# Rotary keys in a cross-attention loop: products with cosine and sine from the bank, another order on four engines

## The chip, the cores and the metric

The kernel runs on one core of a Trainium2 chip. The metric is device time in microseconds (us) from start to end of one execution, here the median of several runs. The core has five engines that run their own instruction streams and meet only at semaphores: TensorE (PE in the rows, with its weight loads as PEld), VectorE (DVE), ScalarE (ACT), GpSimd (POOL) and SyncE (SP), whose queue issues all the DMAs of this kernel. Each engine works its instructions in the order in which they were written.

## The reference

Two layers, each a cross-attention with a gated residual and a feed-forward part with a gated residual, over x of 2 x 256 x 128 with a context of 2 x 512 x 128. The change touches the attention of the first layer alone:

```python
lat = layer_norm(latents, ln_lat_g, ln_lat_b)        # latents: layernorm of x
ctx = layer_norm(context, ln_ctx_g, ln_ctx_b)
q = (lat @ Wq).reshape(b, n, HEADS, DHEAD).transpose(0, 2, 1, 3)     # 16 heads of 64
kv = ctx @ Wkv
k, v = jnp.split(kv, 2, axis=-1)
...
k = apply_rope(k, cos[None, None], sin[None, None])  # [x1*cos - x2*sin, x2*cos + x1*sin]
attn = jnp.einsum('bhnd,bhsd->bhns', q, k) * DHEAD ** (-0.5)
attn = jnp.clip(attn, -11.0, 11.0)
attn = jax.nn.softmax(attn, axis=-1)
out = jnp.einsum('bhns,bhsd->bhnd', attn, v)
return out.transpose(0, 2, 1, 3).reshape(b, n, INNER) @ Wo + bo
```

After it come the experts (16, two per step), three rounds of slot attention with a gated recurrent cell, and a last feed-forward part.

## The kernel before

The first attention works on eight pairs p of heads and two batch entries b. Matrix products that must be precise are made of three products of high and low parts: a tile is rounded into its high part (k_hi, q_hi, w_hi, written by ScalarE) and the difference is its low part (k_lo, q_lo, w_lo). All the tiles named here have 128 partitions.

For one pair and one b these steps are made:

- `keys(p, b)` on TensorE fills a bank with the keys (bank bR for b = 0, bK for b = 1) from the weights' high and low parts; `queries(p)` fills bK with the queries of both b.
- The rotation. ScalarE copies the keys to keyT (`k_copy`, semaphore k_cp). SyncE's queue sends keyT to swapT with neighbouring partitions swapped (`swap_halves`, two DMAs, semaphore k_sw). VectorE's `rotate` then multiplies keyT by the cosine and swapT by the signed sine, and adds them into ksum: three operations of 128 x 512. ScalarE makes k_hi (`k_high`), GpSimd k_lo (`k_low`, semaphore k_l). GpSimd also makes w_lo (`w_low`), VectorE q_lo (`q_low`).
- `scores(p, b)` on TensorE: 24 products into the four banks bS. ScalarE takes the exponential in two halves into ex[b] (`exps`), VectorE limits each half in place (`clip`, semaphore clip_s).
- `weighted(p, b)` on TensorE: 64 small products of ex[b] with the values vals[b] into the single bank bV (the last of all into bR). It waits for both halves of `clip`, for the values' DMA (`stage_values`) and for the division that empties bV (nrm_s).
- `divide(p, b)` on VectorE: a reciprocal and a product from bV into otok[b]. Its product waits for `o_tr` to reach n - 1 with n = 2 * p + b + 1, that is, for the transpose of the output just before this one.
- `turn_o(p, b)` on TensorE transposes otok[b] into bT and counts o_tr up; `o_copy` on VectorE copies bT to oT.

The order is written out by hand, one body for each engine (`pe_body`, `act_body`, `dve_body`, `sp_body`, GpSimd's `pool_body`), with the work of neighbouring pairs interleaved: TensorE's body for pair p also makes the queries of p + 1 and the keys of p + 2. The bodies of the first and of the last two pairs are written apart; those of pairs 1 to 5 are a loop on TensorE, ScalarE and VectorE. SyncE's queue loads the weights of the first three expert steps during pairs 0 to 2, in two halves and biases each, among the swaps and the values. Behind the loop TensorE projects the outputs of both b with `wo` (`project`), and VectorE adds the residual and the statistics of the next norm.

Of the kernel before, what the change touches and what calls it, by code (L numbers as in the profile page):

```python
# [12 lines left out]
P = 128  # L13
# [60 lines left out]
def flamingo_kernel(nc, x_in, ctx_in, vec_in, wkq_in, wv_in, rope_in, wo_in, small_in, bo_in, downb_in,  # L74
                    wexp_in, bexp_in, out):
    stack = ExitStack()
    with stack:
# [168 lines left out]
        def bank(name, n=1):  # L246
# [23 lines left out]
        k_ps, k_cp, rope_m, k_sum, k_h, k_l, q_ps, q_h, q_l = (sem(n) for n in (  # L270
            "k_ps", "k_cp", "rope_m", "k_sum", "k_h", "k_l", "q_ps", "q_h", "q_l"))
# [71 lines left out]
        def _(sp):  # L343
# [38 lines left out]
            def sp_body(p, first=False, ahead=2, experts=None):  # L382

                if ahead:
                    swap_halves(p + 1, 1)
                if not first:
                    stage_values(p, 1)
                if experts is not None:
                    load_weights(experts, 0)
                    load_biases(experts)  # L390
                if ahead >= 2:
                    swap_halves(p + 2, 0)
                if experts is not None:
                    load_weights(experts, 1)
                if ahead:
                    stage_values(p + 1, 0)
# [11 lines left out]
            for b in range(B):  # L408
                stage_values(0, b)

# [26 lines left out]
        def _(pool):  # L437
# [30 lines left out]
            def k_low(p, b):  # L468
                pool.wait_ge(k_h, 2 * p + b + 1)
                pool.tensor_tensor(out=k_lo[b][:, :], in0=ksum[b][:, :], in1=k_hi[b][:, :].bitcast(F32),  # L470
                                   op=ALU.subtract).then_inc(k_l, 1)

            def w_low(p):
                pool.wait_ge(w_h, p + 1)
                pool.tensor_tensor(out=w_lo[:, :], in0=wkq[:, bass.ds(p * 2 * P, 2 * P)], in1=w_hi[:, :].bitcast(F32),  # L475
                                   op=ALU.subtract).then_inc(w_l, 1)
# [14 lines left out]
            def pool_body(p, last=False):  # L491

                if not last:
                    w_low(p + 2)
                k_low(p + 1, 0)
                k_low(p + 1, 1)

            with pool.Fori(0, PAIRS - 2) as p:
                pool_body(p)
            pool_body(PAIRS - 2, last=True)  # L500

# [63 lines left out]
        def _(act):  # L565
# [15 lines left out]
            def k_copy(p, b):  # L581
                n = 2 * p + b
                act.wait_ge(k_ps, n + 1)
                need(act, k_sum, n - 1)
                nc.scalar.activation(keyT[b][:, :], kbank[b][:, :], ACT.Copy).then_inc(k_cp, 1)

# [5 lines left out]
            k_copy(0, 0)  # L592
# [6 lines left out]
            def k_high(p, b):  # L599
                act.wait_ge(k_sum, 2 * p + b + 1)  # L600
                need(act, sc_ps, 2 * (2 * p - 2 + b) + 2)
                nc.scalar.activation(k_hi[b][:, :], ksum[b][:, :], ACT.Copy).then_inc(k_h, 1)  # L602
# [24 lines left out]
            k_copy(0, 1)  # L627
# [10 lines left out]
            k_copy(1, 0)  # L638
# [3 lines left out]

            def act_body(p, first=False, ahead=2):
# [23 lines left out]
            act_body(PAIRS - 1, ahead=0)  # L667

# [195 lines left out]
        def _(dve):  # L864
# [68 lines left out]
            def rotate(p, b):  # L933
                n = 2 * p + b + 1
                dve.wait_ge(k_sw[b], 2 * 16 * (p + 1))
                v.tensor_tensor(out=keyT[b][:, :], in0=keyT[b][:, :], in1=rope[:, 0:M], op=ALU.mult).then_inc(rope_m, 1)  # L936
                v.tensor_tensor(out=swapT[b][:, :], in0=swapT[b][:, :], in1=rope[:, M:2 * M],
                                op=ALU.mult).then_inc(rope_m, 1)
                dve.wait_ge(rope_m, 2 * n)
                need(dve, k_l, n - 2)  # L940
                v.tensor_tensor(out=ksum[b][:, :], in0=keyT[b][:, :], in1=swapT[b][:, :], op=ALU.add).then_inc(k_sum, 1)  # L941
# [28 lines left out]

            def o_copy(p, b):
                dve.wait_ge(o_tr, 2 * p + b + 1)
                v.tensor_copy(oT[:, bass.ds(p * T + b * S, S)], bT[:, 0:S]).then_inc(oT_s, 1)
# [27 lines left out]
            rotate(0, 0)  # L1001
            for i in (2, 3, 6, 7):
                v_copy(i)
            q_low(0, bT)
            for i in (10, 11):
                v_copy(i)
            rotate(0, 1)
            for i in (14, 15):
                v_copy(i)
            def dve_body(p, first=False, ahead=2):  # L1010
                if not first:
                    divide(p - 1, 0)
                if ahead:
                    rotate(p + 1, 0)
                clip(p, 0)
                if not first:
                    o_copy(p - 1, 0)
                    divide(p - 1, 1)
                if ahead:
                    rotate(p + 1, 1)  # L1020
                clip(p, 1, (0,))
                if ahead:
                    q_low(p + 1)
                if not first:
                    o_copy(p - 1, 1)
                clip(p, 1, (1,))

# [5 lines left out]
            for b in range(B):  # L1033
                divide(PAIRS - 1, b, (bV, bR)[b])
                o_copy(PAIRS - 1, b)
# [235 lines left out]
        def _(pe):  # L1271
# [25 lines left out]
            def keys(p, b):  # L1297
                pe.wait_ge(w_l, p + 1)
                if b:
                    need(pe, q_l, p)  # L1300
                else:
                    need(pe, k_cp, 2 * p - 1)
# [78 lines left out]
            def pe_body(p, first=False, ahead=2):  # L1381
                scores(p, 0)
                if not first:
                    turn_o(p - 1, 0)
                    weighted(p - 1, 1)
                if ahead:
                    queries(p + 1)
                scores(p, 1)
                if not first:
                    turn_o(p - 1, 1)  # L1390
                if ahead >= 2:
                    keys(p + 2, 0)
                weighted(p, 0)
# [10 lines left out]
            pe.wait_ge(k_cp, 2 * PAIRS - 1)  # L1404
# [340 lines left out]
```

## Time and profile before

| what | value |
| --- | --- |
| time before, median of 3 runs (lowest to highest) | 276.39 us (276.18 to 276.64) |
| the profiled execution's own time, and its span | 275.6 us, 273.8 us |
| busy share of the span: TensorE, weight loads, VectorE | 84%, 63%, 72% |
| ScalarE, GpSimd | 48%, 28% |
| chain that ended last, shares of the span | PE 58%, DVE 21%, ACT 7%, issue 6%, DMA 4% |
| first scores of the attention to the last weighted sums | 31.5 us to 116.4 us of the span |

The busy shares are means over stages with different limits, so the stage that the change touches is read by itself: the chain of waits in order of time tells which engine ended last there, a table by pair tells how long each pair took and how full each engine was, and the timelines tell in which order the instructions met.

### The profile page before, as it was taken

What the parts mean: (1) busy time and instruction counts of PE and PEld (TensorE: products, weight loads), DVE (VectorE), ACT (ScalarE), POOL (GpSimd) and SP (SyncE); (2) the same over time, 40 slices, a digit from 0 to 9 for tenths busy, and PEclk for the clock granted to TensorE, in tenths of its full rate; (3) what the DMA queues carried; (4) which work ended last, traced back from release to release, by engine and by line L of the source; (5) the groups of instructions that cost most, each with busy time, mean ns of one, the idle gap of its engine ahead of it and who ended that gap; (6) DMA issues with size and microseconds to landing.
All of it is one profiled execution on the core that took longest, in us unless ns stands there. A gap on an engine that the chain in (4) does not pass through costs nothing.

```text
span 273.8 us, 6332 instructions
## 1 busy us (share of the span) xinstructions
PE 229.3 (84%) x2296; PEld 172.4 (63%) x2296; DVE 198.4 (72%) x451; ACT 132.4 (48%) x279; POOL 75.6 (28%) x101
## 2 busy tenths in 40 slices
PE   0489979898999999998665999999769879889654
PEld 0268768677787889986223356556558768678434
DVE  3986977889999997525899757767375467466682
ACT  2457666675657747204411245444334656646512
POOL 3675151421515442002643023533231020020020
PEclk9999999999999999999965899999999999999967
DMA  6715389979132132105999418000000000000001
GB/s 197 313 40 212 114 241 286 300 268 287 66 139 96 58 118 80 41 2 198 310 300 301 122 35 271 2 0 2 0 0 1 2 1 0 0 0 0 0 0 38
DMA packets 10626, 30.42 MB, mean 111 GB/s; under 512 B 1632, under 2 KB 2416, under 8 KB 10480
## 3 DMA queue, kind: packets, MB, share of 16 engines
q1 hardware_dynamic: 10608, 30.18, 34.1%
q8 instruction: 11, 0.18, 0.3%
q14 instruction: 7, 0.06, 0.1%
HBM read 21.46 MB, written 0.26 MB: 79 GB/s over the span
## 4 chain that ended last, share of the span: by engine, by line
PE 58%; DVE 21%; ACT 7%; issue 6%; DMA 4%; SPq 2%; POOL 1%; DVEq 0%; ACTq 0%; POOLq 0%
PE bS L1273 26%; PE bV L1273 14%; PE bK L1273 7%; PE bR L1273 4%; DMA swapT<-keyT 3%; DVE work L1079 2%; DVE top L1077 2%; ACT e L793 2%; PE bT L1378 2%; PE bT L1273 2%; PE bT L1539 2%; DMA x_t<-in_x 1%; DVE nmx L1168 1%; PE bS L1547 1%; DVE vs L1177 1%
## 5 line engine op out<-in xcount | busy, mean ns | idle before, releaser
L624 ACT ACTIVATE ex<-bS 128x1024 f32<-128x1024 f32 x32 | 31.9, 1026 | 10.3 <-PE bS L1273 10.2
L1273 PEld LDWEIGHTS bV<-vals,ex 128*64 128x64 f32 x960 | 29.2, 138 | 3.7 <-issue 3.7
L1273 PE MATMUL bV<-vals,ex 128*64 128x65 f32 x960 | 31.3, 223 | 0.0
L958 DVE TENSOR_SCALAR ex<-ex 128x1024 f32<-128x1024 f32 x32 | 28.2, 901 | 2.7 <-ACT ex L624 2.7
L470 POOL TENSOR_TENSOR k_lo<-ksum,k_hi 128x512 fp32r<-128x512 f32 x16 | 22.9, 1430 | 24.3 <-ACT k_hi L602 24.3
L539 POOL TENSOR_TENSOR ps_t<-onehot,sighalf 128x128 f32 (+1 forms) x32 | 16.3, 540 | 36.7 <-PE bS L1547 28.8
L1273 PE MATMUL bS<-wexp,xin 128*64 128x512 f32 x64 | 21.0, 669 | 0.5 <-ACT xin L728 0.5
L1273 PE MATMUL bS<-q_hi,k_hi 64*128 64x256 f32 x128 | 20.1, 304 | 0.5 <-issue 0.5
L1273 PE MATMUL bS<-q_hi,k_lo 64*128 64x256 f32 x128 | 18.5, 279 | 0.0
L1273 PE MATMUL bS<-q_lo,k_hi 64*128 64x256 f32 x128 | 18.4, 278 | 0.0
L793 ACT ACTIVATE e<-bS,nmx 128x256 f32<-128x256 f32 x24 | 11.1, 471 | 11.5 <-DVE nmx L1168 11.5
L936 DVE TENSOR_TENSOR keyT<-keyT,rope 128x512 f32<-128x512 f32 x16 | 13.2, 825 | 4.5 <-DMA swapT<-keyT 4.5
L507 POOL TENSOR_TENSOR xr<-xve,mhalf 128x2 f32<-128x2 f32 x6 | 4.3, 710 | 43.0 <-DVE xve L1041 43.0
L1273 PEld LDWEIGHTS bS<-q_hi,k_hi 64*128 64x128 f32 x128 | 12.4, 185 | 5.7 <-issue 5.2
L475 POOL TENSOR_TENSOR w_lo<-wkq,w_hi 128x256 fp32r<-128x256 f32 x7 | 6.6, 940 | 32.4 <-ACT w_hi L612 32.3
L558 POOL TENSOR_TENSOR rr<-ms,mhalf 128x2 f32<-128x2 f32 x6 | 4.5, 745 | 37.8 <-DVE ms L1150 37.8
L1273 PE MATMUL bS<-vs,e 128*128 128x129 f32 x96 | 13.3, 281 | 1.6 <-DVE vs L1177 1.6
L1273 PEld LDWEIGHTS bS<-vs,e 128*128 128x128 f32 x96 | 11.9, 191 | 2.9 <-DVE vs L1177 2.8
L602 ACT ACTIVATE k_hi<-ksum 128x512 fp32r<-128x512 f32 x16 | 10.2, 636 | 7.1 <-DVE ksum L941 6.8
L941 DVE TENSOR_TENSOR ksum<-keyT,swapT 128x512 f32<-128x512 f32 x16 | 12.4, 772 | 1.0
L1273 PE MATMUL bV<-wexp,hTs 128*64 128x128 f32 x128 | 12.6, 279 | 0.0
L1273 PEld LDWEIGHTS bS<-q_lo,k_hi 64*128 64x128 f32 x128 | 12.6, 187 | 0.0
(304 smaller groups left out, 568.3 us busy)
## 6 DMA issues: line engine op xcount, KB each, us to landing
wexp<-in_wexp SPq DMA_DIRECT2D x16, 768.0 KB, 6.6
vals<-v_sb SPq DMA_DIRECT2D x16, 260.0 KB, 2.4
swapT<-keyT SPq DMA_DIRECT2D x32, 128.0 KB, 2.1
wexp<-in_bexp SPq DMA_DIRECT2D x16, 256.0 KB, 7.7
small<-in_small SPq DMA_DIRECT2D x1, 1160.0 KB, 5.3
wkq<-in_wkq SPq DMA_DIRECT2D x1, 896.0 KB, 7.8
ctx_t<-in_ctx SPq DMA_DIRECT2D x2, 256.0 KB, 3.9
wv<-in_wv SPq DMA_DIRECT2D x1, 512.0 KB, 4.9
```

Source lines behind the costliest of these rows:

```text
L470: pool.tensor_tensor(out=k_lo[b][:, :], in0=ksum[b][:, :], in1=k_hi[b][:, :].bitcast(F32), op=ALU.subtract).then_inc(k_l, 1)
L475: pool.tensor_tensor(out=w_lo[:, :], in0=wkq[:, bass.ds(p * 2 * P, 2 * P)], in1=w_hi[:, :].bitcast(F32), op=ALU.subtract).then_inc(w_l, 1)
L539: ins = pool.tensor_tensor(out=ps_t[:, t * P:(t + 1) * P].rearrange("p (e c) -> p e c", e=2), in0=onehot[:, bass.ds(j * P + t * E * CAP, P ...
L602: nc.scalar.activation(k_hi[b][:, :], ksum[b][:, :], ACT.Copy).then_inc(k_h, 1)
L624: nc.scalar.activation(ex[b][:, d * 4 * S:(d + 1) * 4 * S], bS[d][:, :], ACT.Exp, scale=ATT_SCALE).then_inc(exp_s, 1)
L793: nc.scalar.activation(e1[b][:, m * S:(m + 1) * S], work1[b][:, m * S:(m + 1) * S], ACT.Exp, scale=-1.0, bias=nmx[b][:, m:m + 1], accum_ou ...
L936: v.tensor_tensor(out=keyT[b][:, :], in0=keyT[b][:, :], in1=rope[:, 0:M], op=ALU.mult).then_inc(rope_m, 1)
L941: v.tensor_tensor(out=ksum[b][:, :], in0=keyT[b][:, :], in1=swapT[b][:, :], op=ALU.add).then_inc(k_sum, 1)
L958: v.tensor_scalar(out=part, in0=part, scalar1=EXP_HI, scalar2=EXP_LO, op0=ALU.min, op1=ALU.max).then_inc(clip_s, 1)
L1077: v.max(out=top8[:, :], in_=src[:, :]).then_inc(pick_s, 1)
L1079: v.match_replace(out=work[:, :], in_to_replace=top8[:, :], in_values=src[:, :], imm_value=-1.0)\
L1273: return nc.tensor.matmul(o, a, b, start=start, stop=stop)
```

## The change

1. The tiles keyT and ksum go. A tile prod[b] of 128 x 1024 holds both products: VectorE's new `times_rope` multiplies the bank, read twice through a broadcast, by cosine and sine in one operation of 128 x 1024. ScalarE's `k_copy` goes.
2. The DMAs of `swap_halves` move the sine product instead of the raw keys; the sign of the sine changes places for that (the vector V_SIGN). VectorE's `add_swapped` adds what arrives to the cosine product, in place: ksum is now the first half of prod.
3. `k_low`, and `w_low` from pair 2 on, move from GpSimd to VectorE; GpSimd's loop goes.
4. `o_copy` moves from VectorE to ScalarE.
5. The bodies of TensorE, ScalarE, VectorE and SyncE are written in another order. `divide` gets one more wait, on the division before it.

```diff
-        keyT = [sb(f"keyT{b}", M) for b in range(B)]
+        prod = [sb(f"prod{b}", 2 * M) for b in range(B)]
...
-        ksum = [sb(f"ksum{b}", M) for b in range(B)]
+        ksum = [prod[b][:, 0:M] for b in range(B)]
...
             def swap_halves(p, b):
-                sp.wait_ge(k_cp, 2 * p + b + 1)
+                sp.wait_ge(rope_m, 2 * p + b + 1)
                 for c in range(2):
-                    sp.dma_start(swapT[b][c::2, :], keyT[b][1 - c::2, :]).then_inc(k_sw[b], 16)
+                    sp.dma_start(swapT[b][c::2, :], prod[b][1 - c::2, M:2 * M]).then_inc(k_sw[b], 16)
...
             def sp_body(p, first=False, ahead=2, experts=None):
-                if ahead:
-                    swap_halves(p + 1, 1)
                 if not first:
                     stage_values(p, 1)
                 if experts is not None:
                     load_weights(experts, 0)
                     load_biases(experts)
+                if ahead:
+                    stage_values(p + 1, 0)
                 if ahead >= 2:
                     swap_halves(p + 2, 0)
+                    swap_halves(p + 2, 1)
                 if experts is not None:
                     load_weights(experts, 1)
-                if ahead:
-                    stage_values(p + 1, 0)
...
             def act_body(p, first=False, ahead=2):
-                if ahead:
-                    k_copy(p + 1, 1)
                 exps(p, 0)
-                if first:
+                exps(p, 1, (0,))
+                if ahead >= 2:
                     w_high(p + 2)
                 if ahead:
+                    q_high(p + 1)
                     k_high(p + 1, 0)
-                if ahead >= 2 and not first:
-                    w_high(p + 2)
-                exps(p, 1, (0,))
-                if ahead:
-                    q_high(p + 1)
+                if not first:
+                    o_copy(p - 1, 0)
                 exps(p, 1, (1,))
-                if ahead >= 2:
-                    k_copy(p + 2, 0)
+                if not first:
+                    o_copy(p - 1, 1)
                 if ahead:
                     k_high(p + 1, 1)
...
-            def rotate(p, b):
-                n = 2 * p + b + 1
+            def times_rope(p, b):
+                dve.wait_ge(k_ps, 2 * p + b + 1)
+                need(dve, k_l, 2 * p + b - 1)
+                v.tensor_tensor(out=prod[b][:, :].rearrange("p (n m) -> p n m", n=2),
+                                in0=kbank[b][:, :].unsqueeze(1).broadcast_to([P, 2, M]),
+                                in1=rope[:, :].rearrange("p (n m) -> p n m", n=2), op=ALU.mult).then_inc(rope_m, 1)
+
+            def add_swapped(p, b):
                 dve.wait_ge(k_sw[b], 2 * 16 * (p + 1))
-                v.tensor_tensor(out=keyT[b][:, :], in0=keyT[b][:, :], in1=rope[:, 0:M], op=ALU.mult).then_inc(rope_m, 1)
-                v.tensor_tensor(out=swapT[b][:, :], in0=swapT[b][:, :], in1=rope[:, M:2 * M],
-                                op=ALU.mult).then_inc(rope_m, 1)
...
+                dve.wait_ge(rope_m, 2 * p + b + 1)
+                v.tensor_tensor(out=ksum[b], in0=ksum[b], in1=swapT[b][:, :], op=ALU.add).then_inc(k_sum, 1)
...
             def divide(p, b, bank_=bV):
                 n = 2 * p + b + 1
+                need(dve, nrm_s, n - 1)
                 dve.wait_ge(av_ps, n)
                 o = bank_[:, 0:4 * (DH + 1)].rearrange("p (g d) -> p g d", d=DH + 1)
                 v.reciprocal(rd[:, :], o[:, :, DH]).then_inc(rcp_s, 1)
...
                 need(dve, o_tr, n - 1)
...
             def queries(p, dst=bK):
-                pe.wait_ge(k_cp, 2 * p + 2)
+                if dst is bK:
+                    pe.wait_ge(rope_m, 2 * p + 2)
```

VectorE's body for a pair is now `clip(p, 0)` first half, `divide(p - 1, 1)`, `clip(p, 0)` second half, `add_swapped(p + 1, 0)`, `clip(p, 1)` first half, `w_low(p + 2)`, `q_low(p + 1)`, `k_low(p + 1, 0)`, `clip(p, 1)` second half, `divide(p, 0)`, `add_swapped(p + 1, 1)`, `times_rope(p + 2, 0)`, `k_low(p + 1, 1)`, `times_rope(p + 2, 1)`. TensorE's is `scores(p, 0)`, `weighted(p - 1, 1)`, `scores(p, 1)`, `queries(p + 1)`, `turn_o(p - 1, 0)`, `weighted(p, 0)`, `keys(p + 2, 0)`, `turn_o(p - 1, 1)`, `keys(p + 2, 1)`.

On TensorE, in the loop over pairs 1 to 5, this stood before between the scores of (p, 0) (last row of them first) and those of (p, 1); otok0 is the divided output of (p - 1, 0), bV receives `weighted(p - 1, 1)`, bK the queries:

```order
L1273 MATMUL bS1<-q_lo,k_hi0 128x256 x2
L1375 ISA
L1378 MATMUL bT<-ident,otok0 128x128 [waits oT_s,nrm_s]
L1378 MATMUL bT<-ident,otok0 128x128
L1356 ISA
L1357 REGISTER_ALU [waits clip_s]
L1273 MATMUL bV<-vals1,ex1 64x65 [waits nrm_s,v_st1]
L1273 MATMUL bV<-vals1,ex1 64x65 x31
L1307 ISA
L1273 MATMUL bK<-l_hi,w_hi 128x512 [waits k_cp]
```

In the changed loop the transpose of otok0 stands behind the scores of (p, 1) and the queries, directly ahead of `weighted(p, 0)`:

```order
L1276 MATMUL bS1<-q_lo,k_hi1 128x256 x2
L1310 ISA
L1276 MATMUL bK<-l_hi,w_hi 128x512 [waits rope_m]
L1276 MATMUL bK<-l_hi,w_lo 128x512
L1276 MATMUL bK<-l_lo,w_hi 128x512
L1381 MATMUL bT<-ident,otok0 128x128 [waits oT_s,nrm_s]
L1381 MATMUL bT<-ident,otok0 128x128
L1359 REGISTER_ALU
L1360 REGISTER_ALU [waits clip_s]
L1276 MATMUL bV<-vals0,ex0 64x65 [waits nrm_s,v_st0]
```

So `turn_o(p - 1, 0)` has moved back past one `weighted`, one `scores` and the queries.

On VectorE, in the same loop, this stood before around the division of (p - 1, 1), from the first half of `clip(p, 0)`:

```order
L958 TENSOR_SCALAR ex0<-ex0 128x1024 [waits exp_s]
L956 REGISTER_ALU
L958 TENSOR_SCALAR ex0<-ex0 128x1024 [waits exp_s]
L973 ISA [waits o_tr]
L973 COPY oT<-bT 128x256
L963 REGISTER_ALU
L965 RECIPROCAL rd<-bV 128x4 [waits av_ps]
L968 TENSOR_TENSOR otok1<-bV,rd 128x256 [waits o_tr,rcp_s]
```

And this stands there in the changed loop:

```order
L954 TENSOR_SCALAR ex0<-ex0 128x1024 [waits exp_s]
L71 ISA
L960 REGISTER_ALU [waits nrm_s]
L962 RECIPROCAL rd<-bV 128x4 [waits av_ps]
L965 TENSOR_TENSOR otok1<-bV,rd 128x256 [waits o_tr,rcp_s]
L952 REGISTER_ALU
L954 TENSOR_SCALAR ex0<-ex0 128x1024 [waits exp_s]
```

The division, with its wait for o_tr, now stands between the two halves of `clip(p, 0)`, where it stood behind both.

## Rows read from the trace of the kernel before

**Rows 1.** Chain of waits in order of time, one pair: start, duration (us), what.

```profile
86.75 1.63 PE bS L1273 x24
88.38 0.37 PE bT L1378 x2
88.75 2.02 PE bV L1273 x64
90.76 0.89 PE bK L1273 x3
...
93.65 0.07 issue
```

**Rows 2.** Stretches from one pair's first scores to the next's; columns in its first line.

```profile
core 0: us, PE busy (x) PEld busy (x) DVE busy (x) ACT busy (x) POOL busy (x), PEclk, DMA share, GB/s
31.50:41.27 9.77, 8.05 (x121) 6.41 (x121) 8.18 (x11) 6.42 (x10) 4.21 (x4) 1.00 0.75 227
41.27:52.94 11.67, 10.56 (x191) 8.72 (x190) 10.12 (x18) 7.14 (x10) 3.71 (x3) 1.00 0.96 288
52.94:65.02 12.08, 10.63 (x190) 8.73 (x189) 10.21 (x18) 7.03 (x10) 3.27 (x3) 1.00 0.85 275
...
86.75:97.59 10.84, 10.77 (x191) 8.74 (x191) 10.61 (x18) 7.02 (x10) 4.13 (x3) 1.00 0.27 99
```

**Rows 3.** TensorE's waits from 31.5 to 117 us: total, times, longest (us).

```profile
PE bK L1273 <- DVE q_lo L945: 3.7, 3, 1.4
```

**Rows 4.** VectorE's timeline in a pair: start, duration (us), line, operation, [idle before].

```profile
91.36 0.42 DVE L968 TENSOR_TENSOR otok<-bV,rd 128x256 f32<-128x256 f32 x1
91.70 0.68 DVE L936 TENSOR_TENSOR keyT<-keyT,rope 128x512 f32<-128x512 f32 x1
...
93.02 1.10 DVE L941 TENSOR_TENSOR ksum<-keyT,swapT 128x512 f32<-128x512 f32 x1
94.05 1.77 DVE L958 TENSOR_SCALAR ex<-ex 128x1024 f32<-128x1024 f32 x1
...
96.67 1.27 DVE L958 TENSOR_SCALAR ex<-ex 128x1024 f32<-128x1024 f32 x1
```

**Rows 5.** GpSimd's timeline in the same pair.

```profile
93.54 1.73 POOL L470 TENSOR_TENSOR k_lo<-ksum,k_hi 128x512 fp32r<-128x512 f32 x1
```

**Rows 6.** VectorE's timeline at three other places.

```profile
63.34 0.68 DVE L945 TENSOR_TENSOR q_lo<-bK,q_hi 128x512 fp32r<-128x512 f32 x1
63.94 0.41 DVE L973 COPY oT<-bT 128x256 f32 x1
...
104.57 0.69 DVE L958 TENSOR_SCALAR ex<-ex 128x1024 f32<-128x1024 f32 x1
105.17 0.68 DVE L945 TENSOR_TENSOR q_lo<-bK,q_hi 128x512 fp32r<-128x512 f32 x1
...
116.81 0.42 DVE L973 COPY oT<-bT 128x256 f32<-128x256 f32 x1 [1.58 <-PE bT L1378]
```

**Rows 7.** TensorE's timeline at three places.

```profile
20.35 0.47 PE L1273 MATMUL bT<-l_hi,w_hi 128*128 128x512 f32 x1 [0.78 <-ACT keyT L585]
...
64.17 0.47 PE L1273 MATMUL bK<-c_hi,w_hi 128*128 128x512 f32 x1 [1.16 <-DVE q_lo L945]
...
116.33 0.44 PE L1378 MATMUL bT<-ident,otok 128*128 128x128 f32 x2
```

**Rows 8.** Chain of waits in order of time: before the loop, two swaps, behind the loop.

```profile
30.76 0.69 DVE v_sb L950
...
34.41 2.44 DMA swapT<-keyT
...
50.68 4.88 DMA swapT<-keyT
...
121.19 0.89 PE bR L1273 x8
...
122.67 0.49 DVE xb L1049
```

More of the change, by code:

```diff
@@ L409, in _ @@
                 stage_values(0, b)
+            swap_halves(1, 1)
             sp.wait_ge(x_l, 1)
@@ L469, in k_low @@
                 pool.wait_ge(k_h, 2 * p + b + 1)
-                pool.tensor_tensor(out=k_lo[b][:, :], in0=ksum[b][:, :], in1=k_hi[b][:, :].bitcast(F32),
+                pool.tensor_tensor(out=k_lo[b][:, :], in0=ksum[b], in1=k_hi[b][:, :].bitcast(F32),
                                    op=ALU.subtract).then_inc(k_l, 1)
@@ L490, in _ @@
             k_low(0, 1)
[L491 to L500, printed above, removed]
             pool.wait_ge(k_l, 2 * PAIRS)
@@ L667, in _ @@
             act_body(PAIRS - 1, ahead=0)
+            o_copy(PAIRS - 1, 0)
+            o_copy(PAIRS - 1, 1)
             def h_turned(b):
@@ L1000, in _ @@
             dve.wait_ge(sin_s, 1)
-            rotate(0, 0)
-            for i in (2, 3, 6, 7):
+            times_rope(0, 0)
+            for i in (2, 3):
                 v_copy(i)
+            times_rope(0, 1)
+            for i in (6, 7):
+                v_copy(i)
+            add_swapped(0, 0)
             q_low(0, bT)
@@ L1006, in _ @@
                 v_copy(i)
-            rotate(0, 1)
+            add_swapped(0, 1)
+            times_rope(1, 0)
             for i in (14, 15):
                 v_copy(i)
+            times_rope(1, 1)
             def dve_body(p, first=False, ahead=2):
+                clip(p, 0, (0,))
                 if not first:
-                    divide(p - 1, 0)
+                    divide(p - 1, 1)
+                clip(p, 0, (1,))
                 if ahead:
[L1014 to L1020, printed above, removed]
+                    add_swapped(p + 1, 0)
                 clip(p, 1, (0,))
+                if ahead >= 2:
+                    w_low(p + 2)
                 if ahead:
                     q_low(p + 1)
-                if not first:
-                    o_copy(p - 1, 1)
+                    k_low(p + 1, 0)
                 clip(p, 1, (1,))
+                divide(p, 0)
+                if ahead:
+                    add_swapped(p + 1, 1)
+                if ahead >= 2:
+                    times_rope(p + 2, 0)
+                if ahead:
+                    k_low(p + 1, 1)
+                if ahead >= 2:
+                    times_rope(p + 2, 1)
             dve_body(0, first=True)
@@ L1032, in _ @@
             dve_body(PAIRS - 1, ahead=0)
-            for b in range(B):
-                divide(PAIRS - 1, b, (bV, bR)[b])
-                o_copy(PAIRS - 1, b)
+            divide(PAIRS - 1, 1, bR)
             def moments(src, b, u):
@@ L1300, in keys @@
                     need(pe, q_l, p)
-                else:
-                    need(pe, k_cp, 2 * p - 1)
+                need(pe, rope_m, 2 * p - 1 + b)
                 cols = slice(b * M, (b + 1) * M)
@@ L1383, in pe_body @@
                 if not first:
-                    turn_o(p - 1, 0)
                     weighted(p - 1, 1)
+                scores(p, 1)
                 if ahead:
                     queries(p + 1)
-                scores(p, 1)
+                if not first:
+                    turn_o(p - 1, 0)
+                weighted(p, 0)
+                if ahead >= 2:
+                    keys(p + 2, 0)
                 if not first:
                     turn_o(p - 1, 1)
-                if ahead >= 2:
-                    keys(p + 2, 0)
-                weighted(p, 0)
                 if ahead >= 2:
@@ L1716 @@
     cols += [np.broadcast_to(g, (D,)) for n in ("g_xattn", "g_ffn") for g in a[n]]
-    cols += [np.where(np.arange(P) % 2, 1, -1).astype(np.float32)]
+    cols += [np.where(np.arange(P) % 2, -1, 1).astype(np.float32)]
     vec = np.stack(cols, axis=1)
```

37 lines of the change are left out of this document (17 added, 20 removed).

## The prediction, made before the changed kernel was run

> **What bounds the kernel now.** I read the chain of waits first. From 31.5 to 116.4 us, the eight pairs of heads, nearly every piece of it is TensorE. [rows 1] is one pair of the full loop: scores 1.63 us, transpose 0.37, weighted sums 2.02, queries 0.89, and one gap of 0.07. The same three again and two `keys`, each like the queries, complete it. Without gaps a pair is 2 x 1.63 + 2 x 0.37 + 2 x 2.02 + 3 x 0.89 = 10.71 us. Then the table by pair [rows 2]: late pairs take 10.84 us, so TensorE has almost nothing to give there. The pairs at 41.27 and 52.94 take 11.67 and 12.08, and the first 9.77. The list of TensorE's waits names the reason: three waits for q_lo, 3.7 us in all [rows 3]. VectorE came late to q_lo since `rotate`, ahead of it, waited for swaps that took 4.88 us beside the expert weights, against 2.44 [rows 8].
>
> VectorE looks full as well, 10.61 of 10.84 us [rows 2], but part of that is stretching: at 94.05 a `clip` took 1.77 us where GpSimd's k_lo ran from 93.54 for 1.73 [rows 4, 5]; where GpSimd was silent it took 0.69 [rows 6]. Three operations of this pair are stretched, by 1.08, 0.58 and 0.41 us (1.10 against 0.69 for the sum): 2.07 us.
>
> **The change part by part.** Terms are against the profiled execution of 275.6 us (span 273.8); the median is 276.39, so I add 0.8 at the end.
>
> *VectorE's load.* A 512-wide operation starts 0.60 us after the one before it, whether it reads a bank or not (104.57 to 105.17; 63.34 to 63.94) [rows 6]. The trace has no operation like `times_rope`, 1024 wide from a bank. Below it is the `clip` of the same width, 0.69 us; above it four of the 256-wide otok that reads a bank through a broadcast, 4 x 0.42 = 1.68 [rows 4]. I take 2 x 0.60 = 1.2, by q_lo, which is the nearest row: two tensors, one of them a bank, one result per element. The Trainium skill (VectorE: DVE Perf Modes, "The TRN2 errata — SBUF-src ops pay a fixed extra latency per instruction") gives (N + 151) / 0.96 ns for such an operation, an estimate of 1.22 us here, which would leave the sum as it is. Out per pair: four products, 4 x 0.60, two oT copies, 2 x 0.41 [rows 6], and the 2.07 of stretching. In: two `times_rope`, 2.4, two `k_low`, 1.2, a `w_low` of half the width at 0.3 to 0.6. From 10.6 that makes 10.6 - 5.3 + 4.0 = 9.3 us, 1.4 below TensorE's 10.7. So it does not become the bound by its load.
>
> What the row shows here also meets a rule. VectorE counts as nearly full, and the Trainium skill (Perfetto Trace Analysis, "Optimizing Scalar/DVE Operations") says of a saturated VectorE to move work from it to ScalarE or GpSimd, while warning that GpSimd and VectorE share a read port. By the first half alone, with no stretching given back, the load would be 10.6 - 3.2 + 4.0 = 11.4 us, over TensorE's 10.7 and under the 12.00 found below, so that the sum would stay and VectorE's bound only be nearer. The stretched rows side with the warning.
>
> *The new order: a wait closes on itself.* `divide(p - 1, 1)` waits for o_tr to reach 2p - 1, which is `turn_o(p - 1, 0)`. That was harmless when the transpose stood right behind `scores(p, 0)`. Now it stands behind `scores(p, 1)` and the queries, and VectorE holds the second half of `clip(p, 0)`, queued behind that division, while TensorE's next item, `weighted(p, 0)`, needs both that clip and that division. With t = 0 at a pair's first scores, by [rows 1]: `weighted(p - 1, 1)` 1.63, `scores(p, 1)` 3.65, queries 5.28, `turn_o(p - 1, 0)` 6.17; its record is 0.44 long, to 6.61 [rows 7]. VectorE's step: +0.04 until it starts behind a transpose (116.33 + 0.44 to 116.81) [rows 6, 7], otok starts 6.65; +0.34 to the next start (91.36 to 91.70) [rows 4]; `clip` 0.69, to 7.68; +0.15 until TensorE starts behind VectorE (63.34 + 0.68 to 64.17) [rows 6, 7]. So `weighted(p, 0)` starts at 7.83 and not at 6.17 + 0.37 = 6.54: **1.29 us idle on TensorE per pair**, in pairs 1 to 7 (pair 0 has no division behind it). A pair of the loop then takes 10.71 + 1.29 = 12.00 us.
>
> Nothing else is later than that. From that clip, started at 7.0, VectorE has seven starts of 0.6 or less and is at the second division by 11.2, which waits for `turn_o(p - 1, 1)` at 11.1; then 0.4, 0.6, 1.2, 0.6 and 1.2 bring it to 15.1, that is 3.1 of the next pair; clip and reciprocal end at 3.95. It then idles to 6.65, 2.7 us. k_lo of (p, 1) is ready at about 2, needed at 3.65; `times_rope` frees bK at 3.1, needed at 5.28.
>
> *Swaps and SyncE's queue.* A swap is issued behind `times_rope(p + 2, 0)`, at 13.4; two issues of 0.5, then 2.44 to 4.88 us [rows 8], make 16.9 to 19.3; the sum that wants it comes at 12.0 + 7.6 = 19.6. It is hidden, the slowest by 0.3. The three q_lo waits go with that. In the queue `stage_values` and half of each expert load now stand around swaps that wait longer; the values asked for at 9.9 are wanted at 19.8, the weights only after the loop.
>
> *ScalarE* loses the copies and gets oT; at 7.02 of 10.84 busy [rows 2] it hides both.
>
> *Ahead of the loop.* The queries no longer wait 0.78 us for a key copy [rows 7]. The first scores wait for the last value copy on VectorE, which ended at 31.45 [rows 8]; one `add_swapped` and one `times_rope` (0.6 + 1.2) take the place of the three operations of `rotate` (3 x 0.6) ahead of it, and TensorE hands the values over 0.8 earlier. I put the start at 30.8: -0.7. Pair 0: scores of (0, 1) now wait directly for the first exponentials, some 0.3 us, but the q_lo wait, at most 1.4 [rows 3], goes: -1.1 against 9.77.
>
> *Behind the loop.* VectorE's first residual waited behind an oT copy until 122.67, while TensorE had gone on from its bank bK to bR at 121.19 [rows 8]; the copy is ScalarE's now, but the residual of bR ends later anyway: -0.3, between 0 and -1.5.
>
> *Sum.* Start -0.7; pair 0 -1.1; pair 1 12.00 against 11.67, +0.3; pair 2 against 12.08, -0.1; pairs 3, 4, 5 against about 10.85, +1.15 each; pairs 6 and 7, 1.29 each; end -0.3. That is -0.7 - 1.1 + 0.3 - 0.1 + 3.45 + 2.6 - 0.3 = +4.15. 275.6 + 4.15 = 279.8; on the median's footing **280.6 us**. The stall at 1.15 to 1.45 per pair moves it by 1; the gains at the start and in pair 0 at none or double, by 1.8 each way; so 278.2 to 283 for this case.
>
> **The rivals.** *Faster: the stall does not occur.* If VectorE reached the division only after 6.6 anyway, or o_tr were met from earlier counts, TensorE would run without gaps: start -0.7, pair 0 -1.1, pairs 1 and 2 at 10.71 (-1.0, -1.4), the others -0.1 each, end -0.3: -4.8, hence 271.6. For it: 3.7 us of waits do go [rows 3]. Against it: the count in the code, and that a VectorE as late as that would be the bound itself. Chance 0.06. A balance of gain and stall near zero needs half the stall: 0.03.
>
> *VectorE becomes the bound.* If `times_rope` costs over 1.2 + 2.7 / 2 = 2.55 us, the idle time is used up and each further microsecond counts twice per pair. At 3.4, twice its upper bound, pairs 1 to 5 take 12.0 + 2 x (3.4 - 1.2) - 2.7 = 13.7, +8.5: 289. Against it: q_lo shows no surcharge for a bank. Chance 0.05.
>
> *The swap arrives late* while expert weights load. It decides from 5.2 us per DMA; one more microsecond in two pairs gives 282.6, inside the range. Chance 0.06.
>
> **How the numbers follow.** Forecast 0.80, swap late 0.06, VectorE bound 0.05, faster 0.06, same 0.03. The range goes from 277.8 to 284.0: the forecast's own, widened for the late swap; left out are the faster case and VectorE as the bound. Faster by over 0.2% (about what a measurement of this kernel can tell from no change) 0.06, within it 0.03, slower 0.91.
>
> **What would show it.** Right: TensorE idle some 1.3 us ahead of `weighted` into bV once per pair, put down to VectorE's `clip`; VectorE idle over 2 us per pair behind a transpose; pairs of 12.0 us, early and late alike; no wait for q_lo; `times_rope` near 1.2 us; `clip` at 0.69 throughout. Wrong: late pairs of 10.7, the otok product starting before the transpose of the output before it, or VectorE without idle time in the loop.

## The result, and the profile after

The changed kernel takes 277.26 us (median of 32 runs, 275.31 to 281.06) against 275.91 us before (32 runs, 274.2 to 288.71): a ratio of 1.005, 95% interval 1.0031 to 1.007. It is slower, by about 1.4 us, where 4.2 us were forecast (280.6, range 277.8 to 284.0). Ratios leave disturbed runs out and medians don't, so the two can differ by up to a per cent.

First the list of TensorE's waits in the changed kernel, 29 to 122 us (engine, line, releaser: total us, times, longest):

```profile
PE bV L1276 <- DVE ex L954: 9.2, 7, 1.4
...
PE bS L1276 <- ACT ex L606: 0.5, 1, 0.5
...
```

The three waits for q_lo [rows 3] are gone; in their place stands one wait per pair for `clip`, in seven pairs, and in pair 0 one of 0.5 us for the first exponentials, forecast as 0.3. The stretches by pair, as in [rows 2]: pair 0, pairs 1 and 2, and the last of the loop.

```profile
30.42:38.83 8.41, 7.92 (x121) 6.55 (x121) 6.68 (x11) 5.31 (x7) 0.00 (x1) 1.00 0.82 269
38.83:50.49 11.66, 10.29 (x190) 8.89 (x190) 9.35 (x18) 6.59 (x10) 0.00 (x0) 1.00 0.74 227
50.49:62.15 11.66, 10.29 (x190) 8.89 (x190) 9.13 (x17) 6.60 (x10) 0.00 (x0) 1.00 0.95 281
85.46:97.12 11.66, 10.29 (x190) 8.90 (x189) 9.12 (x17) 6.59 (x10) 0.00 (x0) 1.00 0.24 91
```

Every pair of the loop takes 11.66 us, whether the DMAs are busy (0.95) or not (0.24). Before, the early pairs took 11.67 and 12.08 and the late ones 10.84. VectorE is at 9.1 to 9.4 us of it, no longer full. TensorE's timeline in pair 1 (start, duration, line, operation, [idle before]):

```profile
44.10 0.50 PE L1276 MATMUL bK<-l_hi,w_hi 128*128 128x512 f32 x1
44.44 0.39 PE L1276 MATMUL bK<-l_hi,w_lo 128*128 128x512 f32 x1
44.67 0.39 PE L1276 MATMUL bK<-l_lo,w_hi 128*128 128x512 f32 x1
44.90 0.38 PE L1381 MATMUL bT<-ident,otok 128*128 128x128 f32 x2
46.65 2.09 PE L1276 MATMUL bV<-vals,ex 128*64 128x65 f32 x64 [1.37 <-DVE ex L954]
...
49.48 0.38 PE L1381 MATMUL bT<-ident,otok 128*128 128x128 f32 x2
49.62 0.47 PE L1276 MATMUL bK<-c_hi,w_hi 128*128 128x512 f32 x1
```

VectorE's timeline at the same place:

```profile
39.47 1.22 DVE L920 TENSOR_TENSOR prod<-bR,rope 128x1024 f32<-128x1024 f32 x1
...
43.13 0.18 DVE L962 RECIPROCAL rd<-bV 128x4 f32<-128x4 f32 x1
45.38 0.42 DVE L965 TENSOR_TENSOR otok<-bV,rd 128x256 f32<-128x256 f32 x1 [2.08 <-PE bT L1381]
45.73 0.68 DVE L954 TENSOR_SCALAR ex<-ex 128x1024 f32<-128x1024 f32 x1
```

The reciprocal of the division ends at 43.31, its product waits 2.08 us for the transpose started at 44.90, the second half of `clip` follows at 45.73 and TensorE's `weighted` at 46.65. This is the closed chain of the forecast. `times_rope` takes 1.22 us.

The profiled run of the changed kernel has a span of 274.1 us, only 0.3 longer than before, while the output product behind the loop starts at 119.51 against 117.38. So 1.8 us come back behind the attention. Some 0.6 of that belong to the change. VectorE's first residual starts 3.92 us behind the start of the output product, and started 5.29 behind it before (122.67 [rows 8]); the first product of the expert selection then starts 29.10 behind it and not 29.72.

```profile
123.43 0.48 DVE L1052 SCALAR_TENSOR_TENSOR xb<-bK,tg,xb 128x256 f32<-128x256 f32 x1 [3.95 <-PE bK L1276]
```

Another 1.0 lies in one stage behind that, over the same 34 products of TensorE, first of the kernel before, then of the changed one (columns as in [rows 2]; the granted clock is the third number from the end):

```profile
147.00:157.00 10.00, 9.44 (x34) 4.55 (x34) 8.41 (x16) 1.77 (x5) 2.07 (x4) 0.69 0.68 205
```

```profile
148.50:157.50 9.00, 8.43 (x34) 3.92 (x34) 8.41 (x16) 1.65 (x5) 2.06 (x4) 0.81 0.60 201
```

TensorE was granted a mean of 0.69 in the one run and 0.81 in the other, between its two levels in both. No edit touches this stage, so I read the two kernels by stretches from here on.

| kernel (profiled run) | first scores at | first scores to output product | behind it | span |
| --- | --- | --- | --- | --- |
| before, first and second profile | 31.54, 31.97 | 85.84, 86.92 | 156.4, 156.3 | 273.8, 275.2 |
| changed, first and second profile | 30.42, 30.09 | 89.09, 89.01 | 154.6, 154.5 | 274.1, 273.6 |

### The profile page after: what moved, and what is told of

It reads as the page before. It is cut to its first block, busy times and chain, and to the rows that moved or that the text cites. A ratio compares the mean times of both kernels' runs of the same rounds, so it can differ in the third digit from the quotient of the medians.

```text
span 274.1 us, 6283 instructions
## 1 busy us (share of the span) xinstructions
PE 226.7 (83%) x2296; PEld 172.8 (63%) x2296; DVE 190.1 (69%) x439; ACT 129.0 (47%) x279; POOL 48.4 (18%) x81
## 2 busy tenths in 40 slices
DMA packets 10626, 30.42 MB, mean 111 GB/s; under 512 B 1632, under 2 KB 2416, under 8 KB 10480
## 4 chain that ended last, share of the span: by engine, by line
PE 67%; DVE 18%; ACT 6%; issue 4%; DMA 1%; POOL 1%; SPq 0%; DVEq 0%; ACTq 0%; POOLq 0%
PE bS L1276 29%; PE bV L1276 17%; PE bK L1276 7%; PE bR L1276 5%; DVE work L1082 2%; DVE top L1080 2%; ACT e L776 2%; DVE ex L954 2%; PE bT L1381 2%; PE bT L1276 2%; PE bT L1543 1%; DVE nmx L1171 1%; DMA x_t<-in_x 1%; PE bS L1551 1%; DVE vs L1180 1%
## 5 line engine op out<-in xcount | busy, mean ns | idle before, releaser
L954 DVE TENSOR_SCALAR ex<-ex 128x1024 f32<-128x1024 f32 x32 | 21.8, 686 | 1.4 <-ACT ex L606 1.2
L965 DVE TENSOR_TENSOR otok<-bV,rd 128x256 f32<-128x256 f32 x15 | 6.4, 424 | 16.1 <-PE bT L1381 15.4
L584 ACT ACTIVATE k_hi<-prod 128x512 fp32r<-128x512 f32 x16 | 10.1, 631 | 15.7 <-DVE prod L927 15.7
L625 ACT ACTIVATE oT<-bT 128x256 f32 (+1 forms) x16 | 6.0, 378 | 14.8 <-PE bT L1381 14.6
L1276 PEld LDWEIGHTS bS<-q_hi,k_lo 64*128 64x128 f32 x128 | 12.5, 187 | 0.0
L1276 PE MATMUL bS<-sn,k1T 128*128 128x256 f32 x48 | 11.7, 386 | 0.5 <-DVE sn L1165 0.5
L1276 PEld LDWEIGHTS bV<-wexp,hTs 128*64 128x64 f32 x128 | 10.7, 136 | 1.3 <-issue 1.3
```

Source lines behind the costliest of these rows:

```text
L584: nc.scalar.activation(k_hi[b][:, :], ksum[b], ACT.Copy).then_inc(k_h, 1)
L625: nc.scalar.activation(oT[:, bass.ds(p * T + b * S, S)], bT[:, 0:S], ACT.Copy).then_inc(oT_s, 1)
L954: v.tensor_scalar(out=part, in0=part, scalar1=EXP_HI, scalar2=EXP_LO, op0=ALU.min, op1=ALU.max).then_inc(clip_s, 1)
L965: v.tensor_tensor(out=otok[b][:, :].rearrange("p (g d) -> p g d", d=DH), in0=o[:, :, 0:DH], in1=bc(rd[:, :], DH), op=ALU.mult).then_inc(nr ...
L1276: return nc.tensor.matmul(o, a, b, start=start, stop=stop)
```

## The experiments

The theory: the product of `divide(p - 1, 1)` waits for a transpose that now stands late in TensorE's order, and TensorE's next item waits for VectorE in turn. The rivals: the gap has another owner (the swaps, the low parts on VectorE, the transposes' new place).

**The wait relaxed.** otok has one buffer for each b, so the transpose before last is enough.

```diff
-                need(dve, o_tr, n - 1)
+                need(dve, o_tr, n - 2)
...
-            with dve.Fori(1, PAIRS - 2) as p:
+            dve_body(1)
+            with dve.Fori(2, PAIRS - 2) as p:
```

> The changed kernel, but the product of a division waits for the transpose two before it (the last reader of the same otok buffer) and not for the one just before it; pair 1 of VectorE's loop is written out so that no wait is against zero. Theory (the wait closes the circle, and TensorE's own work in the new order is 10.29 us a pair): the seven idles of 1.2 to 1.4 us before `weighted` into bV vanish, pairs of 10.3 us, about 9.4 us less than the changed kernel, 268 us. Rival 1 (0.4 us of work per pair was only hidden in the idle time, and the pair is 10.7 without it): 270.5 us. Rival 2 (the idle comes from something else, as the exponentials or a swap): an idle stays, 274 us or more.

Measured: 269.84 us, ratio to before 0.9774 (0.9725 to 0.9822). TensorE's timeline in the same pair:

```profile
45.02 0.39 PE L1277 MATMUL bK<-l_lo,w_hi 128*128 128x512 f32 x1
45.25 0.38 PE L1382 MATMUL bT<-ident,otok 128*128 128x128 f32 x2
45.56 2.09 PE L1277 MATMUL bV<-vals,ex 128*64 128x65 f32 x64
...
48.15 0.40 PE L1277 MATMUL bR<-c_lo,w_hi 128*128 128x512 f32 x1
48.38 0.38 PE L1382 MATMUL bT<-ident,otok 128*128 128x128 f32 x2
48.52 0.48 PE L1277 MATMUL bK<-c_hi,w_hi 128*128 128x512 f32 x1
```

The gap is gone, and one number of code was its cause: the rest of the change gains some 6 us, the wait costs over 7. The stretches of pairs 1, 2 and 4:

```profile
39.18:49.38 10.20, 10.20 (x192) 8.87 (x191) 9.46 (x18) 6.48 (x10) 0.00 (x0) 1.00 0.73 211
49.38:61.63 12.25, 10.34 (x190) 8.85 (x189) 8.86 (x16) 6.59 (x10) 0.00 (x0) 1.00 1.03 326
71.83:82.02 10.19, 10.19 (x190) 8.86 (x189) 9.33 (x17) 6.48 (x10) 0.00 (x0) 1.00 0.31 117
```

A pair without any gap takes 10.2 us, and not the 10.71 of the forecast. One pair (the second row), with the DMAs busy throughout, lost 2.05 us. Its waits:

```profile
PE bV L1277 <- DMA vals<-v_sb: 1.5, 1, 1.5
PE bR L1277 <- DVE w_lo L936: 0.5, 1, 0.5
```

**The transpose back in its old place**, with the old wait.

```diff
                 if not first:
+                    turn_o(p - 1, 0)
                     weighted(p - 1, 1)
...
-                if not first:
-                    turn_o(p - 1, 0)
                 weighted(p, 0)
```

> The changed kernel with one line of TensorE's body moved: turn_o(p - 1, 0) stands behind scores(p, 0) again, as before the change; the wait of the division stays. Theory: the idle goes as well, since the transpose is over when VectorE reaches the division; but a transpose between scores and weighted sums costs 0.37 us and not 0.14, and the queries 0.89 and not 0.80, so pairs of 10.6 us, about 2 us more than with the wait mended: 270 us. Rival 1 (the place of a transpose costs nothing): the same as with the wait mended.

Measured: 273.29 us, ratio 0.9801 (0.9706 to 0.9896), not to be told from the relaxed wait by its ratio. The stretch from the first scores to the output product, 81.64 us against 81.24, is the finer reading: 0.40 longer. Its third pair lost 0.6 us less to a late transfer (11.80 us in pairs of 10.36, against 12.25 in pairs of 10.20), so the place itself costs about 1.0 over the stretch. TensorE's timeline shows the transpose in the old place:

```profile
73.69 0.44 PE L1381 MATMUL bT<-ident,otok 128*128 128x128 f32 x2
74.06 2.08 PE L1276 MATMUL bV<-vals,ex 128*64 128x65 f32 x64
```

Here it takes 0.37 us from its start to the next item. Behind the queries, in the kernel with the relaxed wait, it takes 0.31 (45.25 to 45.56), and the queries ahead of it 0.80 and not 0.89; between two `keys` it takes 0.14 (48.38 to 48.52). So the new place does make the pair shorter, by 0.16 us (10.36 against 10.20), half of what was expected, and removing either the place or the count removes the gap.

**The clip ahead of the division**, with the changed kernel's order and wait kept.

```diff
-                clip(p, 0, (0,))
+                clip(p, 0)
                 if not first:
                     divide(p - 1, 1)
-                clip(p, 0, (1,))
```

> The changed kernel with its wait as it is, but VectorE does the second half of clip(p, 0) ahead of the waiting division and not behind it. Theory (TensorE's weighted(p, 0) waits for both the division, whose bank it overwrites, and the clip queued behind it): the clip's 0.7 us leaves the chain, the division's wait stays; TensorE idles 0.67 us in place of 1.37 ahead of weighted(p, 0), now put down to otok, pairs of 10.96 us, about 4.9 us less over seven pairs: 272.4 us. Rival 1 (only the clip holds TensorE): no idle, pairs of 10.2 to 10.3 us, about 268 to 270 us as with the relaxed wait. Rival 2 (the later clip is not what ends the wait): unchanged, 277 us.

Measured: 271.97 us, ratio 0.9859 (0.9812 to 0.9907), 0.4 us from the theory's number. TensorE's list of waits, and one of the seven places:

```profile
PE bV L1275 <- DVE otok L965: 4.7, 7, 0.7
```

```profile
44.88 0.38 PE L1380 MATMUL bT<-ident,otok 128*128 128x128 f32 x2
45.94 0.48 PE L1275 MATMUL bV<-vals,ex 128*64 128x65 f32 x9 [0.68 <-DVE otok L965]
```

The gap is half as long and now belongs to the division. So both links held TensorE, as the forecast had it: the emptying of bV, and the clip queued behind it.

**The kernel before with only the two transposes moved**, behind the queries and behind the first keys.

```diff
                 if not first:
-                    turn_o(p - 1, 0)
                     weighted(p - 1, 1)
                 if ahead:
                     queries(p + 1)
-                scores(p, 1)
                 if not first:
-                    turn_o(p - 1, 1)
+                    turn_o(p - 1, 0)
+                scores(p, 1)
                 if ahead >= 2:
                     keys(p + 2, 0)
+                if not first:
+                    turn_o(p - 1, 1)
```

> The kernel before, with its two transposes per pair moved on TensorE alone: turn_o(p - 1, 0) behind queries(p + 1), turn_o(p - 1, 1) behind keys(p + 2, 0). Theory (a transpose behind a 512-wide product is cheaper, some 0.2 to 0.4 us each): late pairs fall from 10.84 to at most 10.6, where VectorE's own load stops them, and early ones not at all: 1 to 2.5 us less than before. Rival 1 (the place of a transpose costs nothing): 276 us, no change. Rival 2 (VectorE, which copies bT in this kernel, now waits for a later transpose): 1 to 4 us more than before.

Measured: 278.38 us, ratio 1.0075 (1.004 to 1.0109), slower, as rival 2 had it. TensorE's waits, and VectorE's copy of bT in one of the pairs:

```profile
PE bK L1273 <- DVE q_lo L945: 5.8, 6, 1.4
```

```profile
68.27 0.42 DVE L973 COPY oT<-bT 128x256 f32 x1 [0.57 <-PE bT L1378]
```

Each transpose is cheaper here too, 0.31 us, but VectorE copies bT to oT in this kernel, now waits for the transpose that it copies, and q_lo stands behind that: six waits in place of three [rows 3], about 0.86 us each in pairs 2 to 5. The better place only pays together with the other moves.

**The low parts back on GpSimd**, with the relaxed wait.

```diff
+            with pool.Fori(0, PAIRS - 2) as p:
+                pool_body(p)
+            pool_body(PAIRS - 2, last=True)
...
-                if ahead >= 2:
-                    w_low(p + 2)
...
-                    k_low(p + 1, 0)
...
-                if ahead:
-                    k_low(p + 1, 1)
```

> The changed kernel with the mended wait of the division, and k_low and w_low back on GpSimd, as before the change. Theory (VectorE has time to spare either way: 9.1 us of load less 1.6 for the low parts plus some 2 of stretching against 10.3 of TensorE): within 0.7 us of the mended kernel, 268 us, with operations of VectorE stretched again. Rival (the move of the low parts is where the gain of the early pairs came from): 2 us or more slower than the mended kernel.

Measured: 271.32 us, ratio 0.9842 (0.9779 to 0.9904), not to be told from the relaxed wait by its ratio; first scores to output product 81.99 us against 81.24. By that stretch it is 0.75 us slower, between the two expectations, and 0.59 of that is one pair, the one behind the late transfer (10.79 us against 10.20); the two after it take 10.25 and 10.20, where the relaxed wait has 10.19 and 10.20. The stretching that the forecast saw before (a `clip` of 1.77 us beside k_lo [rows 4, 5]) hardly returns (the mean `clip` takes 0.73 us, against 0.69), since k_lo now mostly meets VectorE idle or reading a bank; VectorE waits for it instead. Two rows of VectorE's timeline, the second with its wait:

```profile
72.80 1.22 DVE L932 TENSOR_TENSOR prod<-bR,rope 128x1024 f32<-128x1024 f32 x1
75.10 1.23 DVE L932 TENSOR_TENSOR prod<-bK,rope 128x1024 f32<-128x1024 f32 x1 [1.09 <-POOL k_lo L470]
```

So, with the wait relaxed, this part of the change is worth under a microsecond, and not the 2.07 us per pair by which it frees VectorE. The Trainium skill (Perfetto Trace Analysis, "Optimizing Scalar/DVE Operations") says that moving work from a saturated VectorE to GpSimd may make sense, and that the read port which the two share may keep it from helping. Its second half fits the stretched rows of before; here, where VectorE is busy 9.33 of 10.19 us without GpSimd, GpSimd's help gained nothing.

**The expert loads spread.** The lost 2.05 us of one pair looked like bulk ahead of the values: two halves of expert weights and two biases are issued between 44.1 and 47.1 us, the values at 47.68. First each half alone behind the swaps, one per pair, once with the relaxed wait and once without it.

```diff
-                if experts is not None:
-                    load_weights(experts, 0)
-                    load_biases(experts)
...
-                if experts is not None:
-                    load_weights(experts, 1)
+                if experts is not None and experts < 2 * early:
+                    load_weights(experts // 2, experts % 2)
+                    if experts % 2:
+                        load_biases(experts // 2)
```

> The kernel with the relaxed wait (product waits for the transpose before last) lost one stretch of 2.05 us in its third pair: that pair took 12.25 us against 10.20 in its others, TensorE waiting 1.46 us for a value transfer that landed 9.6 us after its issue and 0.45 us for w_lo, while 768 KB halves of expert weights stood ahead in the same queues. Here the six halves are issued one per pair, behind the swaps, in pairs 0 to 5, and not two between pairs 0 and 2. Theory (the queue of bulk loads ahead of the values is the cause): every pair about 10.2 us, no wait for vals, 269.8 - 2.05 = 267.8 us. Rival (the transfers only meet elsewhere): another pair waits for vals or swapT as long, 269 to 270 us.

> The changed kernel, its wait as it is, with the expert halves issued one per pair. Theory: in the changed kernel the stall of 1.37 us per pair covers the late values, so nothing is gained: pairs of 11.66 us, within 0.7 us of 277.3 us. Rival (transfers cost the changed kernel something that its list of TensorE's waits does not show): 275 to 276 us.

Measured: with the relaxed wait 275.45 us, ratio 0.9957 (0.9915 to 1.0); with the wait as it is 279.25 us, 1.0132 (1.0082 to 1.0182). Both are worse than without the spreading, so the theory of these runs fell, and the second missed upwards, which neither of its expectations had. The profile of the first (272.24 us) is the fastest of its 12 executions and 3.2 us under their median, so what the others lost besides isn't shown. Its waits, and the start of the chain that ended its longest one:

```profile
PE bV L1275 <- DVE ex L952: 3.1, 1, 3.1
PE bV L1275 <- DMA vals<-v_sb: 2.4, 2, 1.3
```

```profile
95.24 3.86 DMA swapT<-prod
99.10 0.02 issue
99.12 0.70 DVE prod L925
```

Without the relaxed wait the pairs stayed at 11.65 us, but for one gap of 1.4 us in the last pair, ahead of `weighted(6, 1)` at 110.35. The list of waits names no releaser, but the values that it needs were issued at 103.98, behind a half and two biases, and landed at 110.3:

```profile
PE bV L1274 <- issue: 1.4, 1, 1.4
```

```profile
DMA to landing us min/median/max: 6.3/6.3/6.3
```

At the same place in the first run the values, issued at 100.07, took 6.3 us as well, and landed some 0.5 us behind the end of the `clip` that the list names. With the relaxed wait three pairs now lost time to transfers and not one. Spreading the load had not helped; what is issued ahead of a transfer that is soon wanted was the next suspect, as `stage_values(p + 1, 1)` came 0.6 us behind a half, or 1.8 where two biases came between. So each half now stands right behind `stage_values(p, 1)` and far ahead of the next transfer, and the biases come behind the last values.

```diff
                 if experts is not None:
-                    load_weights(experts, 0)
-                    load_biases(experts)
+                    load_weights(experts // 2, experts % 2)
...
-                if experts is not None:
-                    load_weights(experts, 1)
...
-            for p in range(early):
+            for p in range(PAIRS - 2):
                 sp_body(p, first=p == 0, experts=p)
...
+            for j in range(early):
+                load_biases(j)
```

> The relaxed wait, with the six 768 KB halves of expert weights spread over pairs 0 to 5, each issued right behind stage_values(p, 1), and the biases of the early experts only behind the last values. With the halves behind the swaps three pairs waited 1.1 to 1.3 us for vals or longer for a swap, as stage_values(p + 1, 1) is issued 0.6 us behind such a half and wanted some 7 us later. Theory A (what counts is how long before its use a value transfer is queued behind bulk): the transfer behind the half is now stage_values(p + 1, 0), issued about 2.4 us after the half and wanted some 8 us later with no biases between; no wait for vals, all pairs 10.2 us, 2 us less than the relaxed wait alone: 267.8 us. Theory B (each half costs its pair about the same, wherever it stands): several pairs wait a microsecond or more, 270 to 275 us.

> The relaxed wait alone once more, on the same chip as the kernel with the halves early: 269.8 us as in its first measurement, with one late value transfer of 1.5 us in the third pair. If the third pair's loss is luck of that one profile, it is absent here.

Measured: 266.83 us, ratio 0.9672 (0.9644 to 0.97), the best of all; the relaxed wait alone on the same chip 269.44 us, 0.9777 (0.9744 to 0.9811), again with one wait for vals, of 1.0 us, in the third pair, so that loss was not luck of one profile. Pair 2 of the best kernel, and the landing of the values in 46 to 60 us, first with the relaxed wait alone, then with the halves early:

```profile
49.25:59.44 10.19, 10.19 (x190) 8.86 (x189) 9.24 (x17) 6.49 (x10) 0.00 (x0) 1.00 0.53 185
```

```profile
DMA to landing us min/median/max: 6.1/7.3/9.6
```

```profile
DMA to landing us min/median/max: 2.3/2.5/3.2
```

Theory A's numbers came: all pairs at 10.19, and values that land in 2.5 us where they took 7.3. From the first scores to the output product it is 79.45 us against 80.97. The edit moved the halves and the biases together, so how much each of the two moves gave isn't shown.

**Both kernels once more**, for second profiles.

> The kernel before, unchanged, for a second profile: what of the two first profiles' difference is luck of one run. In them the stretch from the first scores to the output product is 85.84 us before and 89.09 after (+3.25), the stretch ahead of it 31.5 and 30.4, the stretch behind it 156.4 and 154.6; the medians differ by 1.35 only. If before's loop is steady: again 85.8 within 0.3, with waits for q_lo in the first three pairs, and the start and the end vary by about half a microsecond each. If before's loop varies with its swaps: 84 to 87 us, which would explain part of the missing microsecond.

> The changed kernel, unchanged, for a second profile. Theory (its stall is set by program order alone): pairs of 11.66 us again, 89.1 us from the first scores to the output product within 0.1. The stretch ahead of it 30.4 to 31.1 and the stretch behind it 154.5 to 156.2 us, as in the other kernels with the same code there. Rival (the stall moves with transfers or clock): pairs that differ by over 0.2 us.

Measured: 276.24 us, ratio 0.9998 (0.9959 to 1.0037), and 276.6 us, 1.0022 (0.9994 to 1.005). The changed kernel repeated itself, 89.01 us from first scores to output product. The kernel before did not: 86.92 against 85.84, as its third pair took 12.90 us (53.65 to 66.55) and not 12.08. Its waits:

```profile
PE bK L1273 <- DVE q_lo L945: 3.8, 3, 1.4
PE bT L1378 <- DVE otok L968: 1.3, 2, 1.1
```

In this profile the chain passes a swap of 5.99 us where the first had 4.88 [rows 8].

## Why the prediction was right in sign and wrong in size

**Right, by its own signs.** The wait that closes on itself: shown by the relaxed wait, by the transpose put back and by the clip put first, each by its own amount. TensorE idles once per pair ahead of `weighted`, 1.37 us against 1.29 (the step from VectorE's clip to TensorE took 0.24 us, 46.41 to 46.65, against 0.15); `weighted(p, 0)` starts 7.82 us into the pair against 7.83. That the two agree to a hundredth is luck: the transposes started 0.10 earlier than forecast (6.07 against 6.17), and the step from the clip took 0.09 longer. VectorE's load was given as 9.3 us, and is 9.1 to 9.4; `times_rope` as 1.2, and is 1.22. The Trainium skill (VectorE: DVE Perf Modes, "The TRN2 errata — SBUF-src ops pay a fixed extra latency per instruction") gives (N + 151) / 0.96 ns for an fp32 add of two tensors, an estimate of 1.22 us for 1024 elements. The trace agrees with it for this product from a bank. Of the two steps behind the price of 0.60, the first (104.57 to 105.17) is that of a `clip` of 1024 elements and not of a 512-wide product; such a product that reads no bank also takes 0.60 (91.70 to 92.30 in the same trace), so the price stands. No wait for q_lo, early and late pairs alike, `clip` at 0.68. Of its signs only the pair of 12.0 us was missed. Neither VectorE as the bound nor the late swap came about in the changed kernel; late transfers were real, though, of the values above all, and hidden by the gap: they appeared once the gap was gone.

**The step that failed: the dense pair of 10.71 us.** "2 x 0.37 for the transposes and 3 x 0.89" priced each item by what it took in the old order. In the new order queries and transpose together take 0.80 + 0.31 and not 0.89 + 0.37, two `keys` with a transpose between them 0.81 + 0.14 + 0.86 and not 2 x 0.89 + 0.37: 0.49 less per pair, and 10.71 - 0.49 = 10.22 against 10.20 measured without the gap. The wait cost a little more than its 1.29: `weighted(p, 0)` starts 1.75 us behind the transposes (44.90 to 46.65) and 0.31 behind them without the wait, 1.44 in all. So the pair came to 10.22 + 1.44 = 11.66 and not 12.00. The sum by its terms, from the first profiles:

| term | predicted | measured |
| --- | --- | --- |
| start | -0.7 | 30.42 - 31.54 = -1.1 |
| pair 0 | -1.1 | 8.41 - 9.77 = -1.4 |
| pairs 1 and 2 | +0.3, -0.1 | 11.66 - 11.67 = 0.0, 11.66 - 12.08 = -0.4 |
| pairs 3 to 5 | +1.15 each | 11.66 - 10.84 = +0.8 each |
| pairs 6 and 7 | +2.6 | 22.39 - 19.86 (97.52 to 117.38) = +2.5 |
| behind the loop | -0.3 | 154.6 - 156.4 = -1.8 |

In the five pairs of the loop the failed step makes 5 x 0.34 = 1.7 us of the miss, and pair 0 adds another 0.25. From the first scores to the output product it is 89.09 - 85.84 = +3.25, where the terms of that stretch made -1.1 + 0.3 - 0.1 + 3.45 + 2.6 = +5.15.

**What stays open.** The medians differ by 1.35 us, so of the 4.15 forecast 2.8 are missing, and that stretch explains 1.9 of them. The other 0.9 lies ahead of that stretch and behind it, and in before's own loop, where single profiles differ by as much. The first scores start between 30.1 and 31.1 us in the ten profiles with the changed kernel's code there, and between 30.9 and 32.0 in the three with the code of before (two of before, one of it with the transposes moved). The first product of the expert selection starts 29.1 to 29.3 us behind the output product in the ten and 29.7 in the three, so the term forecast as -0.3 is a steady -0.5. From there to the first transposed expert output, the stage whose granted clock is shown above, it takes 8.3 to 9.5 us in the ten and 8.4 to 9.3 in the three. So the 1.0 us that it gave back in the first profiles, and again in the second, was luck. Before's own loop took 85.84 or 86.92 us. An estimate from the means of these profiles is -0.85 for the start, +2.67 for the loop and -0.55 behind it, in all +1.27, close to the 1.35 of the medians; with two profiles of before's loop, how well it holds stays open.

The range missed by 0.5 us at its lower end. Most of that is its footing, a median before of 276.39 us from 3 runs where 32 runs gave 275.91; but the change of 1.35 us by itself still lies just under the 1.4 at which the range began (277.8 - 276.39). The range widened the gap, which was well known, and left the dense pair without any bound, although that number was the larger and came from pieces whose order the change altered.

## What to carry to other kernels

When an instruction is moved, look up which semaphore counts wait for it by number, and loosen them to what the buffers need: here `n - 1` where `n - 2` would do turned a gain of some 6 us into a loss. Price a pair in its new order: here the cost of a small item on TensorE changed with its neighbours, so take rows in which the same neighbours meet, and give the dense time a bound of its own. And when a gap is removed, ask which transfers it had covered, and which bulk loads are issued ahead of them.

## What the runs showed of the hardware

Two transposes of 128 x 128 took 0.37 us between scores and weighted sums (73.69 to 74.06 with the transpose put back), 0.31 behind the queries and 0.14 between two `keys` of 128 x 512 (45.25 to 45.56 and 48.38 to 48.52 with the relaxed wait). There a 512-wide product started 0.23 us behind its like, a transpose 0.23 behind such a product (45.02 to 45.25), and a score product 0.32 behind one (49.06 to 49.38). A 260 KB transfer landed in 2.5 us, or in up to 9.6 with two 768 KB loads and two of 256 KB issued in the 3.6 us ahead of it. TensorE was granted a mean of 0.69 of its full clock in one run and 0.81 in another over the same 34 products, as shown above, and these took 1.0 us longer at the lower mean.
